# Two-image transformer block: routing weights broadcast by DMA, expert tails on four quarters, norm per chunk, router steps re-placed

**Profile.** The page is one execution under the profiler, slowest core; times in us unless marked ns, Lnnn a source line. Parts: engine busy times, 40 slices in busy tenths (PEclk is TensorE's granted clock), DMA queues, the critical chain, the costliest instruction groups (busy, mean ns, idle before and its releaser), DMA issues.

```text
span 332.8 us, 8989 instructions; the slowest of 8 cores (327.9 to 332.8 us)
## 1 busy us (share of the span) xinstructions
PE 285.6 (86%) x3772; PEld 174.2 (52%) x3772; DVE 214.8 (65%) x503; ACT 190.2 (57%) x361; POOL 43.4 (13%) x66
## 2 busy tenths in 40 slices
PE   2787679999999997697879889998969997999996
PEld 1233236666676665523666445545446654575563
DVE  2245846788888887455889678655655569555552
ACT  1399786577777665138647236667672573435441
POOL 8000300000000000050020020124102111211211
PEclk9999779999999999969959699999995999999999
DMA  6999000000000000000000000000000000010000
GB/s 154 294 274 202 19 1 5 4 4 4 4 4 4 5 5 4 2 0 2 0 1 2 0 0 3 0 0 2 1 3 0 1 2 0 0 26 0 0 16 12
DMA packets 4377, 8.81 MB, mean 26 GB/s; under 512 B 2512, under 2 KB 3152, under 8 KB 4208
## 3 DMA queue, kind: packets, MB, share of 16 engines
q1 hardware_dynamic: 4336, 8.23, 10.1%
HBM read 7.82 MB, written 0.40 MB: 25 GB/s over the span
## 4 chain that ended last, share of the span: by engine, by line
PE 63%; DVE 18%; ACT 8%; issue 6%; DMA 3%; POOL 1%; SPq 0%; DVEq 0%; ACTq 0%
PE P L1127 11%; PE P L776 7%; PE P L720 6%; PE P L996 5%; PE P L763 4%; PE P L714 4%; PE P L1149 4%; PE P L1152 4%; DMA x1f<-in_patches 3%; DVE dz_rows L1585 3%; PE P L1049 3%; DVE dsum L1548 3%; PE P L877 2%; PE P L1036 2%; PE P L699 2%
## 5 line engine op out<-in xcount | busy, mean ns | idle before, releaser
L1454 ACT ACTIVATE su<-P 128x448 f32<-128x448 f32 (+3 forms) x48 | 23.8, 498 | 37.9 <-PE P L1127 35.9
L1127 PE MATMUL P<-xm,wmh 128*128 128x448 f32 (+3 forms) x96 | 36.3, 381 | 3.4 <-DVE hh L1848 1.7
L1402 ACT ACTIVATE pt<-P 112x672 f32<-112x672 f32 (+3 forms) x44 | 27.2, 644 | 20.0 <-PE P L1036 19.5
L1848 DVE TENSOR_TENSOR hh<-su,P 128x448 f32<-128x448 f32 (+3 forms) x48 | 26.5, 561 | 11.6 <-ACT su L1454 10.1
L1127 PE MATMUL P<-xm,wml 128*128 128x448 f32 (+3 forms) x96 | 33.3, 349 | 0.0
L996 PE MATMUL P<-kx,qx 128*112 128x336 f32 (+4 forms) x80 | 27.6, 392 | 4.4 <-DVE mx L1729 2.4
L1729 DVE CUSTOM_DVE_ANT_0 masked<-P,con 112x336 f32<-112x336 f32 (+5 forms) x56 | 25.2, 470 | 7.9 <-PE P L996 7.3
L1205 ACT ACTIVATE si<-P,fraw 128x512 f32<-128x512 f32 (+1 forms) x26 | 17.4, 670 | 21.2 <-PE P L714 21.2
L776 PEld LDWEIGHTS P<-dz_rows,xs_rows 64*64 64x64 f32 x784 | 21.3, 133 | 10.4 <-DVE dz_rows L1585 10.4
L1127 PEld LDWEIGHTS P<-xm,wmh 128*128 128x128 f32 (+1 forms) x96 | 18.0, 187 | 15.7 <-issue 9.5
L776 PE MATMUL P<-dz_rows,xs_rows 64*64 64x128 f32 x784 | 24.4, 272 | 1.0 <-DVE dz_rows L1585 1.0
(11 more groups left out here) (232 smaller groups left out, 642.0 us busy)
## 6 DMA issues: line engine op xcount, KB each, us to landing
x1f<-in_patches SPq DMA_DIRECT2D x2, 768.0 KB, 12.3
mraw<-in_w SPq DMA_DIRECT2D x2, 724.0 KB, 18.7
con<-in_con SPq DMA_DIRECT2D x1, 991.0 KB, 14.8
x1f<-in_patches SPq DMA_DIRECT2D x1, 832.0 KB, 13.6
rope<-in_rope SPq DMA_DIRECT2D x1, 588.0 KB, 15.7
x1f<-in_patches SPq DMA_DIRECT2D x1, 512.0 KB, 9.8
own<-in_own SPq DMA_DIRECT2D x1, 392.0 KB, 11.0
w<-in_w SPq DMA_DIRECT2D x1, 384.0 KB, 18.7
```

The costliest lines, as they stand in the source:

```text
L1127: last = mm(P[0:m, b + n % 2, 0:width(c)], w[:, o:o + m], xm[j][:, tok_cols(c)], start=(w is wmh), stop=(w is wml))
L1402: nc.scalar.activation(pt[0:TP, (11 * i + n) % 2, 2 * hp:2 * hp + 2, q0:q1], P[0:TP, b:b + 2, unread:unread + q1 - q0], ACT.Exp, scale=flo ...
L1454: nc.scalar.activation(su[0:r, n % 2, 0:w], P[0:r, 2 + n % 2, 0:w], ACT.Silu).then_inc(S["silu_done"], 1)
L1848: V.tensor_tensor(hh[0:r, g % 2, m % 3, 0:w], su[0:r, m % 2, 0:w], P[0:r, 4 + m % 2, 0:w], ALU.mult).then_inc(S["hh_ready"], 1)
```

**Timings so far.**

| what | before |
|---|---|
| time, median of 3 runs | 334.69 us (334.01 to 337.33) |
| the profiled execution, its span on the slowest core | 334.54 us, 332.8 us |
| PE, DVE, ACT, POOL busy, share of the span | 86%, 65%, 57%, 13% |
| PE busy in 240 to 250, 250 to 260, 300 to 310 us | 7.04, 10.00, 10.00 us |
| granted TensorE clock in the same stretches | 0.99, 0.67, 1.00 |
| chain that ended last, by engine | PE 63%, DVE 18%, ACT 8%, issue 6%, DMA 3% |

**Task.**

```python
att = jax.nn.softmax(scores, axis=-1)                 # 4 heads, causal
y = einsum('bhts,bhsd->bhtd', att, v) ; x = x + y @ wo.T
flat = _rmsnorm(x, ln2_w).reshape(-1, 64)
probs = softmax(flat @ router_w.T)                    # 8 experts
tp, ti = top_k(probs, 2) ; tp = tp / (tp.sum(-1) + 1e-9)
weights = sum(tp[..., None] * one_hot(ti, 8), axis=1)
for e in range(8):                                    # hidden width 170
    hh = silu(flat @ w1[e].T) * (flat @ w3[e].T)
    out = out + weights[:, e:e+1] * (hh @ w2[e].T)
```

**Modification.** The routing weights of each image are stored to DRAM by chunk and read back with each expert's row repeated on 64 partitions, into the space of the attention weights `pt`; the selection products, their copies and the split into high and low parts are gone. The w2 tails of an odd pair lie on swapped halves of the rows, and the tails of two pairs are issued together, in two PSUM banks; the last two pairs of the program are done one at a time. The division by the attention's sums is a step of its own per chunk, image 1's before the experts begin; image 1's output product comes later among the experts. The router takes its top two from the logits before the exponentials are used, and its steps are spread differently. Two score maxima buffers now lie in `yn` and `sq2`.

```diff
         sq2 = sb("sq2", rows)
+        masked = [yn[0:TP, 0:STRIP], sq2[:].rearrange("p t f -> p (t f)")]
         xd2 = sb("xd2", [TP, NT, 2, D])
         xm = each("xm", [128, TOK], F32R)
...
         pt = sb("pt", [128, 2, NH, TOK])
-        bw = sb("bw", [128, 2, 448])
+        bw = [pt[:, i, :, :] for i in range(OWN)]
         su = sb("su", [128, 2, 448])
-        hh = sb("hh", [128, 2, 3, 448])
+        hh = sb("hh", [128, 4, 3, 448])
         zz = sb("zz", [128, 2, 448])
         zacc = sb("zacc", [128, TOK])
...
+                for c in range(2):
+                    sp.wait_ge(S["wts_saved"], 2 * i + c + 1)
+                    sp.dma_start(wts_rows[i, c, :, 0:width(c)], wts[i][:, tok_cols(c)]).then_inc(S["wts_out"], 16)
+                    sp.wait_ge(S["wts_out"], 16 * (2 * i + c + 1))
+                    if i == 0 and c == 0:
+                        sp.wait_ge(S["pv_ps"], 11 * OWN)
+                    for p in range(PAIRS):
+                        for at in range(2):
+                            sp.dma_start(bw[i][64 * at:64 * at + 64, p, tok_cols(c)],
+                                         wts_rows[i, c, 2 * p + at:2 * p + at + 1, 0:width(c)].partition_broadcast(64)
+                                         ).then_inc(S[f"bw_in{i}{c}"], 16)
...
-            def after(i):
-                b = AFTER_BANK[i]
+            def normalise(i, c):
                 if not i:
                     pe.wait_ge(S["smax_read"], FILLS * OWN)
-                pe.wait_ge(S["pv_saved"], 2 * i + 2)
-                for c in range(2):
-                    mm(P[:, DEN_BANK[i] + c, 0:width(c)], con[:, C_DEN:C_DEN + 128], pv[i][:, tok_cols(c)], start=True,
-                       stop=True).then_inc(S["den_ps"], 1)
-                yield
+                pe.wait_ge(S["pv_saved"], 2 * i + c + 1)
+                mm(P[:, DEN_BANK[i] + c, 0:width(c)], con[:, C_DEN:C_DEN + 128], pv[i][:, tok_cols(c)], start=True,
+                   stop=True).then_inc(S["den_ps"], 1)
+                yield
+            def after(i):
+                b = AFTER_BANK[i]
                 pe.wait_ge(S["yn_ready"], 2 * i + 2)
-                if i:
-                    pe.wait_ge(S["wts_ready"], 2)
                 tiled(b, lambda t: yn[:, t * TP:(t + 1) * TP], wo[:], S["wo_ps"])
...
-                def down(g):
-                    c, p = g // 4, g % 4
-                    w = width(c)
-                    if g >= 1:
-                        pe.wait_ge(S["bw_saved"], 8 * j + g)
-                    else:
-                        pe.wait_ge(S["wts_ready"], 2 * j + 2)
+                def mains(g):
+                    c, p, G = g // 4, g % 4, 8 * j + g
+                    if G >= 2:
+                        pe.wait_ge(S["z_ready"], G - 1)
+                    elif G == 0:
                         pe.wait_ge(S["den_log"], 2 * OWN)
-                    mm(P[:, 7, 0:w], selp[:, p, :], wts[j][:, tok_cols(c)], start=True,
-                       stop=True).then_inc(S["bw_ps"], 1)
-                    pe.wait_ge(S["hh_ready"], 24 * j + 3 * g + 3)
-                    if g >= 1:
-                        pe.wait_ge(S["z_ready"], 8 * j + g)
-                    elif not j:
-                        pe.wait_ge(S["den_log"], 2 * OWN)
+                    pe.wait_ge(S["hh_ready"], 3 * G + 2)
                     for e in range(2):
-                        mm(P[64 * e:64 * e + 64, 6, 0:w], w2[:, 3 * p + e, :], hh[:, g % 2, e, 0:w], start=True,
-                           stop=False)
-                    for e in range(2):
-                        last = mm(P[64 * e:64 * e + 64, 6, 0:w], w2[64 * e:64 * e + TAIL, 3 * p + 2, :],
-                                  hh[64 * e:64 * e + TAIL, g % 2, 2, 0:w], start=False, stop=True)
-                    last.then_inc(S["y_ps"], 1)
+                        mm(P[64 * e:64 * e + 64, 6 + p % 2, 0:width(c)], w2[:, 3 * p + e, :], hh[:, G % 4, e, 0:width(c)],
+                           start=True, stop=False)
+                def tails(pairs):
+                    for g in pairs:
+                        c, p, G = g // 4, g % 4, 8 * j + g
+                        pe.wait_ge(S["hh_ready"], 3 * G + 3)
+                    for g in pairs:
+                        c, p, G = g // 4, g % 4, 8 * j + g
+                        for e in range(2):
+                            r = tail_row(p, e)
+                            last = mm(P[64 * e:64 * e + 64, 6 + p % 2, 0:width(c)], w2[r:r + TAIL, 3 * p + 2, :],
+                                      hh[r:r + TAIL, G % 4, 2, 0:width(c)], start=False, stop=True)
+                        last.then_inc(S["y_ps"], 1)
                 for n in range(26):
                     if n < 24:
                         up(n)
                     if n % 3 == 1 and n > 1:
-                        down(n // 3 - 1)
+                        g = n // 3 - 1
+                        mains(g)
+                        if 8 * j + g >= 14:
+                            tails((g,))
+                        elif g % 2:
+                            tails((g - 1, g))
                     yield
...
+            def normalise(i, c):
+                cols = tok_cols(c)
+                act.wait_ge(S["den_ps"], 2 * i + c + 1)
+                nc.scalar.activation(yn[:, cols], P[:, DEN_BANK[i] + c, 0:width(c)], ACT.Ln).then_inc(S["den_log"], 1)
+                act.wait_ge(S["den_log"], 2 * i + c + 1)
+                nc.scalar.activation(yn[:, cols], yn[:, cols], ACT.Exp, scale=-1.0).then_inc(S["rden_ready"], 1)
+                yield
...
+                    act.wait_ge(S["xm_ready"], 2 * i)
                 evacuate(xmh, 128, AFTER_BANK[i], "xd2_ps", "xmh_ready", i, 2, 1)
                 yield
+                for k in range(3):
+                    yield
                 act.wait_ge(S["logit_read"], i + 1)
...
-                evacuate(wth, 40, SPREAD_BANK[i], "wt_ps", "wth_ready", i, 2, 1)
+                if i:
+                    evacuate(wts[i], NE, SPREAD_BANK[i], "wt_ps", "wts_saved", i, 2, 1)
                 yield
             def finish(i):
...
+            def normalise(i, c):
+                dve.wait_ge(S["rden_ready"], 2 * i + c + 1)
+                V.tensor_tensor(yn[:, tok_cols(c)], pv[i][:, tok_cols(c)], yn[:, tok_cols(c)],
+                                ALU.mult).then_inc(S["yn_ready"], 1)
+                yield
...
+                top = 0
+                for k in range(2):
+                    if k:
+                        top = 5
+                        link(V.reduce_max(st2[:, top, :], rs(2), axis=AX.X))
+                    link(V.tensor_tensor(rs(3), rs(2), over_tiles(st2[:, top, :], NE), ALU.is_equal))
+                    link(V.tensor_tensor(rs(3), rs(3), rank, ALU.mult))
+                    if k:
+                        yield
+                    link(V.reduce_max(st2[:, 6, :], rs(3), axis=AX.X))
+                    link(V.tensor_tensor(rs(4 + k), rank, over_tiles(st2[:, 6, :], NE), ALU.is_equal))
+                    if k == 0:
+                        link(V.scalar_tensor_tensor(rs(2), rs(4), NEG, rs(2), ALU.mult, ALU.add))
+                        yield
+                link(V.tensor_tensor(rs(5), rs(5), rs(4), ALU.add))
+                yield
                 dve.wait_ge(S["exp_r"], i + 1)
                 link(V.reduce_sum(st2[:, 1, :], rs(1), axis=AX.X))
                 link(V.reciprocal(st2[:, 1, :], st2[:, 1, :]))
                 link(V.tensor_tensor(rs(1), rs(1), over_tiles(st2[:, 1, :], NE), ALU.mult))
-                yield
-                src = rs(1)
-                for k in range(2):
-                    link(V.reduce_max(st2[:, 4 + k, :], src, axis=AX.X))
-                    link(V.tensor_tensor(rs(3), src, over_tiles(st2[:, 4 + k, :], NE), ALU.is_equal))
-                    link(V.tensor_tensor(rs(3), rs(3), rank, ALU.mult))
-                    yield
-                    link(V.reduce_max(st2[:, 6, :], rs(3), axis=AX.X))
-                    link(V.tensor_tensor(rs(4 + k), rank, over_tiles(st2[:, 6, :], NE), ALU.is_equal))
-                    if k == 0:
-                        link(V.scalar_tensor_tensor(rs(2), rs(4), -2.0, rs(1), ALU.mult, ALU.add))
-                        src = rs(2)
-                    yield
-                link(V.tensor_tensor(rs(5), rs(5), rs(4), ALU.add))
                 link(V.tensor_tensor(rs(1), rs(1), rs(5), ALU.mult))
+                yield
                 link(V.reduce_sum(st2[:, 6, :], rs(1), axis=AX.X))
-                yield
                 link(V.tensor_scalar(st2[:, 6, :], st2[:, 6, :], EPS_TOP, None, ALU.add))
                 link(V.reciprocal(st2[:, 6, :], st2[:, 6, :]))
-                link(V.tensor_tensor(wt[:, :, 0:NE], rs(1), over_tiles(st2[:, 6, :], NE), ALU.mult))
-                V.tensor_copy(wt[:, :, 32:40], wt[:, :, 0:NE]).then_inc(S["wt_ready"], 1)
+                V.tensor_tensor(wt[:], rs(1), over_tiles(st2[:, 6, :], NE), ALU.mult).then_inc(S["wt_ready"], 1)
                 yield
```

(121 more changed lines are left out.)

10 lines of the change are left out of this document (1 added, 9 removed).

**Forecast.** The prediction took a full TensorE to bound the experts from 245 us on. Savings of 7.3 + 6 + 1.5, near 15 us, less 1.5 us given back, made 334.7 - 13.5 = 321.2 us, range 314 to 329.

**Outcome.** The edit saved 3.5% of the run time.

The changed kernel takes 322.81 us (median of four runs, 322.09 to 324.38) against 334.35 us for the kernel before in the same comparison: a ratio of 0.9652, 95% interval 0.9609 to 0.9696. That is 11.5 us faster. The profiled execution took 323.39 us, its span on the slowest core is 321.6 us. In some executions one die runs at a lower clock (0.81 to 0.89 on its cores in one of them) and the kernel takes some per cent longer; the times and ratios here leave those executions out.

A forecast was written before the change was run, and what follows sets the result against it.

The forecast's parts named there:

- work taken off TensorE shortens the span about one for one: Experts, from 245 us on: the chain of waits runs through TensorE's products nearly without a gap, so savings there shorten the span.
- Selection products, 7.3 us by the sum of their rows: Experts on TensorE: the selection products go altogether, saving 4.0 + 3.3 = 7.3 us.
- Tails on four quarters, 6 us: w2 tails in the experts: fourteen of sixteen pairs share their tails on four TensorE quarters, saving some 6 us.
- Earlier norm, 1.5 us at the experts' start: Start of the experts: norming the second image earlier removes most of TensorE's 1.65 us wait for silu, about 1.5 us.
- 1.5 us given back to VectorE and the table loads: Reserve: two close weightings on VectorE and the router's table loads hold the faster TensorE now and then, costing 1.5 us.
- The rival, weights that come so late by DMA that TensorE waits: Experts: late broadcast reads cost 5 us per image; if quarters also don't overlap, about 337 us; no chance of its own.

**Why the time came out as predicted, and the terms of the sum did not.**

The prediction was 321.2 us (314 to 329), faster by over 1%; measured were 322.81 us. The main cause is the one it named: TensorE bounds the experts, and the change takes work off it. With a product of the selection products' size put back alone, the experts took 4.5 us more; with the tails of each pair issued apart and nothing else moved, 3.9 us more. These 8.4 us are most of the 11.9 us by which the experts became shorter (85.3 to 73.4 us). In the second image's part, where no other work stands beside the experts and TensorE idled 0.4 of 36.6 us before, the two come to 2.9 + 2.5 = 5.4 of 5.8 us.

That work taken off TensorE shortens the span about one for one, as the prediction had it, holds in the second image's part alone. There the products' pieces in the chain of waits (what each adds to the chain that ended last) are 5.5 us and the put-backs cost 5.4; in the first image's part the pieces are 6.2 us and the put-backs cost 3.1.

- *Selection products, 7.3 us by the sum of their rows.* Too much. The matmuls overlap their neighbours in the pipeline, so a group's busy time counts time that its neighbours count too: the chain of waits before held 0.40 us for a product of 448 columns whose row says 0.50 us (4.0 over 8). Sixteen pieces of 0.40 and 0.35 us are 6.0 us. Put back, the products cost 2.9 us in the second image and 1.6 in the first.
- *Tails on four quarters, 6 us.* The mechanism is right: the tails' busy time fell from 14.1 to 7.9 us, and 0.91 us now hold four tails where 0.90 us held two. By the chain's pieces the pairing spares 5.7 us, 3.2 of it in the first image; put back, they cost 1.5 us there and 2.5 in the second image, 3.9 in all.
- *Earlier norm, 1.5 us at the experts' start.* This step failed. The wait for silu of 1.65 us went, and a wait of 1.53 us for the copy of the routing weights came, out of the banks that the first w3 products need. With the norm moved back alone, the experts were 0.7 us shorter, not longer, and the wait for silu stayed away: TensorE waited 0.45 us ahead of the second image's output product, which the change puts in front of the third block. With the turned weights in other banks alone, the experts were 1.2 us shorter.
- *1.5 us given back to VectorE and the table loads.* Too small by this count: 6.0 + 5.7 = 11.7 us of pieces went, and put back they cost 8.4 us, so 3.3 us did not arrive, 3.1 of them in the first image, where VectorE has the second image's norm and router beside the experts. TensorE's idle time there fell from 5.2 to 4.5 us with the selection products back and to 4.1 us with the tails apart, so waits account for 1.8 of the 3.1 us; the rest is not shown. In the changed kernel five of TensorE's waits there, 3.1 us in all, end with VectorE's products `hh`, and none ends with ScalarE, so VectorE's part of the cause is seen and that of the table loads is not.
- *What the prediction had no term for: the clock.* 11.9 - 8.4 leaves 3.5 us. The kernel before ran a part of the first image's experts at a low clock on every core; on the slowest, 0.50 of full speed (1.2 of 2.4 GHz) in 250 to 254 us, where its output product took 2.48 us of the chain against 1.35 us after. The changed kernel kept 1.00 in the experts on all cores, and so did every variant that does the weightings (VectorE's products with the routing weights) two together; with tails and weightings moved back the clock fell on all cores. An estimate from the granted clock: before, it was 0.75 and 0.91 in the first two stretches of 10 us on the slowest core and 1.00 behind them, which is 2.5 + 0.9 = 3.4 us of full speed lost, nearly the whole rest. It fits that the three cores that lost 1.7 to 2.0 us had experts 1.3 to 1.6 us shorter than the other five. No run changed the clock alone, and the two put-backs together cost 0.7 us more than one by one, so such a sum is good to about that much.
- *The rival, weights that come so late by DMA that TensorE waits.* It did not come about in the change: a read lands in 2.8 us, and the first weighting, postponed by three blocks, doesn't wait for the reads. With the weightings early again it does, for 0.46 us; with the selection products back as well, the experts took 87.8 us, 2.5 more than before, with some 2 us more of idle time on TensorE in the first image's part (5.6 to 6.4 us for 3.8).

So two terms were too large, one did not come at all, and the reserve was too small; the clock, for which there was no term, made up for most of that. That the total came within 2 us is therefore in part luck. What makes the clock fall at the experts' start before and not after stays open: ahead of it TensorE waited 1.65 us in the one and 1.53 us in the other, and in 246 to 250 us it was busy 2.35 and 2.47 us. In the kernel before it fell there on five cores; on the other three it fell some 30 us into the experts, on one of them behind 4 us in which TensorE was busy 2.26 us while VectorE's router step of 1.19 us stood beside GpSimd's sum. No run here removed either wait in the kernel before, and none puts the router's old order of steps back, so what these add to the clock is not shown.

**What to carry to other kernels.**

Price work that is taken off TensorE by its pieces in the chain of waits, not by the busy time of its group, and ask of each stage whether it has idle time that would take the work in. When a wait is removed, look for what the engine meets next in the same place: here a PSUM bank whose copy stood in another engine's queue behind the same cause. The order of VectorE's work can be worth as much as the products themselves: here keeping its weightings two together, and with that its SBUF-only steps apart from GpSimd's sums, was worth 5.2 us of the experts, and the tail products 3.9 us. And look at the granted clock of both kernels, stretch by stretch, before the terms of a sum are added up.

**What was not expected of the hardware.**

A VectorE product of 56 columns with both inputs in SBUF took 1.18 us beside a GpSimd sum of 1.13 us and 0.22 us without it. Whether two pairs are weighted together changed when VectorE and GpSimd work, and with that whether TensorE's clock fell: 1.00 throughout the experts on all cores with the weightings two together, be the tails paired or apart, and 0.51 in 278 to 282 us on the slowest core without.
